# Four step banks instead of three, and one PSUM bank for an expert tile's transposes and result

## The diff under test

There are four step banks, psum 0, 1, 2 and 5. In the stream, an expert tile's transposes and its result use the two halves of one bank (psum 6), and its hidden values use psum 7. Since the halves share a bank, TensorE now waits before the transposes of a tile until VectorE has read the result of the tile before (where that one began in the stream). The tiles after the stream keep banks of their own. Small products early in the stream that borrowed Y and HID borrow HID and XT, and the spacing near the end of the stream is seven steps whenever the tile before began in the stream: tiles 80 and 81 begin in steps 831 and 834 instead of 827 and 830.

```diff
-    BANKS = 3
+    BANKS = 4
...
-    STEP_BANKS, PAIR, ROUTE, XT, HID, Y = psum[0:3], psum[3], psum[4], psum[5], psum[6], psum[7]
+    STEP_BANKS, PAIR, ROUTE, XT_Y, HID = [psum[0], psum[1], psum[2], psum[5]], psum[3], psum[4], psum[6], psum[7]
+    XT, Y = XT_Y[:, 0:D], XT_Y[:, D:D + DO]
...
-                t = max(t, begin_at[-1] + (PACE if begin_at[-1] + PACE < STEPS else 3))
+                t = max(t, begin_at[-1] + (PACE if begin_at[-1] < STEPS else 3))
...
     def banks(j):
-        return psum[0:3] if begin_at[j] >= STEPS and j % 2 else psum[5:8]
+        if begin_at[j] < STEPS:
+            return XT, HID, Y
+        return (psum[0], psum[1], psum[2]) if j % 2 else (psum[6], HID, psum[5])
     def before(j):
-        return max((i for i in range(j) if banks(i)[0] is banks(j)[0]), default=-1)
+        return max((i for i in range(j) if banks(i)[1] is banks(j)[1]), default=-1)
...
             for j in begins(t):
                 pe.wait_ge(s_row[j % 2], 16 * (j // 2 + 1))
                 xt_up.wait(pe, before(j))
+                if begin_at[before(j)] < STEPS:
+                    yb_up.wait(pe, before(j))
```

More of the change, by code:

```diff
@@ L457, in scalar_stream @@
                 b1_t.wait(act)
-                b1_cp.up(act.copy(b1_col[:, :], HID[:, 0:HC * X]))
+                b1_cp.up(act.copy(b1_col[:, :], XT[:, 0:HC * X]))
             if 106 <= t < 106 + 3 * X and t % 3 == 106 % 3:
@@ L628, in tensor_stream @@
                 for c in range(DC):
-                    i = pe.matmul(Y[0:X, :], beta_at[:, c, e * X:(e + 1) * X], w1_sb[:, e, c, :],
+                    i = pe.matmul(HID[0:X, :], beta_at[:, c, e * X:(e + 1) * X], w1_sb[:, e, c, :],
                                   start=(e == 0 and c == 0), stop=(e == X - 1 and c == DC - 1))
@@ L634, in tensor_stream @@
                 b1_up.wait(pe)
+                wr_up.wait(pe)
                 for k in range(HC):
-                    i = pe.transpose(HID[:, k * X:(k + 1) * X], b1_sb[:, k * P:(k + 1) * P], ident[0:X, 0:X])
+                    i = pe.transpose(XT[:, k * X:(k + 1) * X], b1_sb[:, k * P:(k + 1) * P], ident[0:X, 0:X])
                 b1_t.up(i)
@@ L956, in vector_stream @@
                 dve.wait_ge(s_b1, 16)
-                b1_up.up(dve.tensor_tensor(b1_sb, b1_sb, Y[0:X, :], ALU.add))
+                b1_up.up(dve.tensor_tensor(b1_sb, b1_sb, HID[0:X, :], ALU.add))
             for b in range(NB):
```

## What the kernel has to compute

```python
# x: (6250, 256) f32; src, dst: (100000,) int32, sorted by dst
def gnn(h, src, dst, W, b):                    # h = layernorm(x)
    msg_sum = segment_sum(h[src], dst)
    deg = segment_sum(1, dst)
    agg = msg_sum / maximum(deg, 1)
    return concatenate([h, agg], 1) @ W.T + b
x = x + gnn(layernorm(x), src, dst, W, b)
# then a mixture of 8 experts, two per node, on layernorm(x)
xn = layernorm(layernorm(x)) * gamma + beta
w = softmax of the two largest logits of xn @ Wr + br
for e in range(8):
    h = gelu(xn @ W1[e] + b1[e])               # 256 -> 512, exact gelu
    y = y + (h @ W2[e] + b2[e]) * w[e]         # 512 -> 256
x = x + y
```

## Baseline

| what | value |
|---|---|
| median of 3 runs | 1568.51 us |
| the profiled execution's own time, and its span | 1573.72 us, 1572.2 us |
| TensorE matmul busy | 1196.9 us (76%) |
| GpSimd busy | 1130.0 us (72%) |
| VectorE busy | 770.7 us (49%) |
| ScalarE busy | 499.8 us (32%) |
| gathers L533 | 830, mean 1010 ns, median 952 ns |
| mean granted TensorE clock | 0.878 of full speed |
| last stretch of the chain that ended last | indirect adds L553 and their DMA, from 1511 us to the end |

### One profiled run, no edit

The page is one execution under the profiler, slowest core; times in us unless marked ns, Lnnn a source line. Parts: engine busy times, 40 slices in busy tenths (PEclk is TensorE's granted clock), DMA queues, the critical chain, the costliest instruction groups (busy, mean ns, idle before and its releaser), DMA issues.

```text
span 1572.2 us, 22044 instructions
## 1 busy us (share of the span) xinstructions
PE 1196.9 (76%) x5524; PEld 890.4 (57%) x5524; DVE 770.7 (49%) x2574; ACT 499.8 (32%) x1094; POOL 1130.0 (72%) x1049
## 2 busy tenths in 40 slices
PE   3376886887588876987898598768887877887992
PEld 1144453555356754766676377537765666666892
DVE  9554355446345453563446255525646354564320
ACT  3300031321024421532343035214343344334771
POOL 3577777777777777777777777777777777774323
PEclk9987798888689986997999699969999899898997
DMA  8966453443345444444445344444444444445332
GB/s 260 311 210 187 149 183 115 126 116 111 116 130 126 120 108 112 134 109 133 116 115 127 112 124 124 109 111 131 123 126 119 111 118 127 119 116 138 66 59 34
DMA packets 128442, 203.62 MB, mean 130 GB/s; under 512 B 23484, under 2 KB 95988, under 8 KB 128192
## 3 DMA queue, kind: packets, MB, share of 16 engines
q0 software_dynamic: 60336, 136.52, 34.4%
q1 hardware_dynamic: 64452, 64.36, 13.4%
q10 hardware_dynamic: 3532, 1.34, 0.3%
HBM read 153.66 MB, written 49.27 MB: 129 GB/s over the span
## 4 chain that ended last, share of the span: by engine, by line
PE 40%; POOL 19%; DMA 16%; issue 11%; DVE 9%; ACT 5%; DVEq 1%; ACTq 0%; POOLq 0%
PE psum L605 14%; POOL work L533 12%; DMA work<-h_rows,srcs 11%; PE psum L696 8%; PE psum L673 8%; POOL queue L542 4%; PE psum L618 4%; DMA out_dram<-expert_buf,tok_idx 3%; POOL out_dram L553 3%; DVE acc L916 2%; PE psum L619 1%; PE psum L652 1%; ACT expert_buf L504 1%; DMA h_rows<-region 1%; ACT region L440 1%
## 5 line engine op out<-in xcount | busy, mean ns | idle before, releaser
L533 POOL DMA_INDIRECT work<-h_rows,srcs x830 | 838.0, 1010 | 265.7 <-issue 193.2
L605 PE MATMUL psum<-work 128*128 128x257 f32 x1660 | 578.1, 457 | 247.7 <-DMA work<-h_rows,srcs 203.8
L916 DVE TENSOR_TENSOR acc<-acc,psum 128x257 f32 x830 | 350.0, 422 | 599.8 <-PE psum L605 556.0
L605 PEld LDWEIGHTS psum<-work 128*128 128x128 f32 x1660 | 309.6, 217 | 415.9 <-DMA work<-h_rows,srcs 305.4
L553 POOL DMA_INDIRECT out_dram<-expert_buf,tok_idx x105 | 172.5, 1643 | 111.5 <-DMA out_dram<-expert_buf,tok_idx 57.3
L696 PE MATMUL psum<-region,expert_buf 128*128 x840 | 228.4, 420 | 12.5 <-ACT expert_buf L504 9.8
L673 PE MATMUL psum<-expert_buf 128*128 128x128 f32 x1680 | 218.6, 286 | 4.1 <-ACT expert_buf L496 4.1
L673 PEld LDWEIGHTS psum<-expert_buf 128*128 128x128 f32 x1680 | 213.0, 201 | 12.9 <-ACT expert_buf L496 5.5
L696 PEld LDWEIGHTS psum<-region,expert_buf 128*128 128x128 f32 x840 | 170.0, 210 | 51.0 <-issue 25.8
L504 ACT ACTIVATE expert_buf<-psum,b_col 128x128 f32<-128x128 f32 x420 | 120.2, 370 | 163.7 <-PE psum L673 163.4
L809 DVE TENSOR_TENSOR work<-iota,rel 128x1152 f32<-128x1152 f32 x98 | 126.7, 1293 | 56.7 <-issue 28.4
(11 more groups left out here) (193 smaller groups left out, 780.1 us busy)
## 6 DMA issues: line engine op xcount, KB each, us to landing
expert_buf<-queue SPq DMA_DIRECT2D x105, 130.0 KB
work<-h_rows,srcs POOLq DMA_INDIRECT x830, 2.8
region<-in_L_ffn_W_dram SPq DMA_DIRECT2D x16, 512.0 KB, 6.5
h_rows<-region SPq DMA_DIRECT2D x7, 896.0 KB, 4.9
x_rows<-region SPq DMA_DIRECT2D x7, 896.0 KB, 11.8
own<-h_rows SPq DMA_DIRECT2D x49, 128.0 KB
own<-x_rows SPq DMA_DIRECT2D x49, 128.0 KB
out_dram<-acc SPq DMA_DIRECT2D x49, 128.0 KB, 2.6
```

Of the source, the lines that this page charges most:

```text
L533: pool.indirect_dma_start(grow[:, t % RING, 0:D], None, h_rows, bass.IndirectOffsetOnAxis(srcs[:, t:t + 1], 0)).then_inc(got[t % RING], 16)
L605: summed.up(pe.matmul(STEP_BANKS[t % BANKS][:, 0:GW], hot[:, k, :], grow[:, t % RING, :], start=True, stop=True))
L916: added.up(dve.tensor_tensor(sums, sums, STEP_BANKS[t % BANKS][:, 0:GW], ALU.add))
```

## On the chip

Change in run time: +0.39%.

Over 21 runs each, the kernel after takes 1575.41 us (1570.69 to 1579.19) and the kernel before 1569.55 us (1563.29 to 1573.28). The ratio is 1.0039, with a 95% interval of 1.0028 to 1.0051: slower by 0.4%, or 6 us.

The account below looks back on a forecast made before the run. The prediction took GpSimd, issuing gathers, to bound the kernel where the change acts. It summed 1568.5 + 0 in the stream + 0 to 3 at the end to about 1570 us, and predicted 1569.5 us, range 1562 to 1580.

Parts of the forecast that it names:

- the second: Outcome for the whole kernel: slower by over 0.3%, chance 0.27, against 0.56 for within 0.3%.
- GpSimd bounds the stream: Stream, 900 to 1200 us: GpSimd's 233.27 us of work plus 0.3 us gaps fill 299 of 300 us.
- The fourth bank removes at most 28.1 us that bound nothing: 300 to 1400 us: the fourth bank removes at most TensorE's 28.1 us of step-bank waits, where TensorE is not the bound.
- The term for one tile: Stream: waiting for VectorE's read moves each tile's transposes by about 0.6 us, 46 us over some 77 tiles.
- It fits into the 153.1 us of waiting for gathers: 300 to 1400 us: the net 18 us of added waiting fits into TensorE's 153.1 us of gather waits, costing 0.
- The end: From 1400 to 1500 us TensorE lies on the chain: about five tiles cost 3 us, less some bank waits.
- The strongest way to the other side: Stream: reads behind VectorE's routing work fill GpSimd's ring, 0.3 us at each of 77 tiles comes through, 1592 us.

## Afterwards

### Why the prediction was right, and where its terms were off

The prediction was 1569.5 us, in a range of 1562 to 1580, with no change as the likeliest case; measured were 1575.41 us, slower by 0.39%. The range held the time, and the side was not the likeliest one but the second, to which it gave 0.27. The range was 18 us wide for an effect of 6, so that it held the time is in part luck. What the prediction had right is why 121.7 us of new stalls on TensorE cost so little; where the 6 us come from it had only in part.

**The main cause.** The loss is the wait that guards the shared bank: TensorE may not transpose a tile until VectorE has read the result of the tile before. With that wait and the new spacing added to the kernel before, its three step banks and its separate banks kept, the kernel took 1573.58 us, 1.0047 times the kernel before (1.0026 to 1.0069), the whole loss. With everything of the change kept and only VectorE's read moved to the front of its step, it took 1565.37 us, 0.9982 times (0.9965 to 1.0), and nothing of the loss was left. The new spacing alone was worth 0.9994 (0.9976 to 1.0012).

**"GpSimd bounds the stream" held.** The gaps before its gathers stayed at 0.3 us with the change, at 233.27 us of busy time between 900 and 1200 us in both kernels. So 121.7 us of new stalls on TensorE between 300 and 1400 us cost only 6 us.

**"The fourth bank removes at most 28.1 us that bound nothing" held.** The wait for a step bank fell from 28.1 to 2.8 us, but with the new wait and only three banks it fell to 9.3 as well, so most of the fall is not the fourth bank's. The change with it (1.0039) and the wait without it (1.0047) can't be told apart.

**The term for one tile was mis-sized.** The prediction had 0.6 us for each tile, from one place in the timeline. Measured were 121.7 us over 69 tiles, 1.76 us each. At the place that was read TensorE had other transposes to do in between, which hid a part of the way. Where it has none and VectorE is not late, the wait is 1.05 us, which stands again and again on the timeline after: the product ends, VectorE adds the step's sums (0.42 us) and then reads the result (0.42). At that price 69 tiles make 72 us, an estimate; the rest comes from tiles at which VectorE has more ahead of the read, such as a list of tiles (stalls of 3.22 and 6.38 us) or one-hot matrices for later steps (3.43 us). An average from the rows needs several places, and the other engine's whole order of work in that step.

**"It fits into the 153.1 us of waiting for gathers" held for most of the stream and, as far as the runs show, failed at its end.** That was the step that hid the loss. The slack is not one account. A stall early in the stream is paid for by the next wait for a gather. When only the stalls of the last nine tiles of the stream were cut, by moving VectorE's read to the front of its step for these alone (111.6 of the 121.7 us up to 1400 us remained, but 4.6 instead of 18.1 us between 1341 and 1431), the kernel took 1564.01 us, 0.9982 times the kernel before (0.9964 to 0.9999). In the last 190 us the slack was too small: TensorE last waited for a gather at 1223 us, the gathers ended at 1415.7, and the stalls in between left it 14.8 us behind at the last step, against 7.9 before and 5.1 with the read moved for all tiles, in one profile each. After the last gather a lag of TensorE can go into the chain of routing, expert tiles and indirect adds that ends the kernel; that it does so in full is argued and not measured.

**The end was given 0 to 3 us; the whole change measured 6.** Five tiles of 0.6 us were counted. In the last 90 us of the stream alone, from 1341 us, lie eight stalls of 18.1 us in all. The lag at the last step grew by less, from 7.9 to 14.8 us, which is 6.9.

**The strongest way to the other side named the right mechanism and the wrong path.** It had the read standing behind VectorE's routing work, which the trace shows: at 1413.3 us TensorE stands for 3.2 us while VectorE finishes a list of tiles. But it expected the gather ring to fill, and 1592 us. No sign of a full ring is in the trace after: no gather waited for TensorE by more than the gap of 0.3 us that every gather has.

**Why the guard is there at all.** It can't be left out to save the time. The Trainium skill, "PSUM — Partial Sum Buffer", section "PSUM bank collisions raise a hardware error", says that TensorE writing and VectorE reading the same bank on the same partitions at once is an error even at different columns, and asks for a guard by bank, not by address. No run here shows a collision, since every kernel with a shared bank kept the guard; what the runs show is its price, 121.7 us of waiting, and that the order of VectorE's work sets it.

**What stays open.** The stalls of the last nine tiles of the stream and those of the tiles before did not add up. With the read moved for the earlier tiles alone the kernel took 1566.78 us, 1.0002 times the kernel before (0.9985 to 1.0018), though the last tiles still stalled for 17.3 us. Its timeline fits a lag that either part can work off (TensorE was in step with the gathers at 1333 us and at 1407), but how many microseconds of the end each microsecond of lag costs is not settled: the lag in one profile each went from 5.1 to 14.9 us while the time between the last gather and the end went from 146.7 to 154.8 without following it closely. The two kernels that moved the read for a part of the tiles ran on a chip on which no kernel with the loss was timed. No run moved the read in the kernel before, which has no guard, so a gain of its own from that order of work is not excluded; and the fourth bank was never timed without the guard's wait. Whether the kernels with the read moved are truly faster than the kernel before is not settled either, with intervals that end at 1.0 and 0.9999.

### What to carry to other kernels

When two buffers are put into one bank, look at what the reader does ahead of its read in program order: the wait can cost all that stands there, and here moving the read to the front of its step gave the whole loss back (0.9982 times the kernel before, against 1.0039). Slack on an engine that follows a pacing engine is local. Sum the stalls backward from the point where the pacing ends to the last time the follower waited for it, and compare them with the slack of that stretch and not of the whole stream: in this kernel 111.6 of 121.7 us of stalls could stay without a loss that could be measured.

### What the runs showed of the hardware

TensorE was busy for 28 us less in the profile of after than in that of before (1168.5 against 1196.9 us), for the same 5524 matmuls, and its mean granted clock was 0.89 against 0.878. The two clocks alone would make about 16 of the 28 us, an estimate; the rest is not explained. The time did not follow: the kernel was slower.

The clock went with how long TensorE waited for the read, and not with the time. The median of the mean granted clock over a kernel's executions was 0.878 before (0.867 to 0.886 in 35) and 0.877 with the spacing alone, 0.881 to 0.884 in the three kernels with 41.3 to 73.5 us of that wait, and 0.888 to 0.890 in the three with 111.6 to 121.8 us. One of these last three took 1564.01 us, the shortest time of all. How much of its stalls TensorE got back by the higher clock was not separated.
